# Second dense attention ahead of the first one's transposes, routed logits and q transposes at other quarters of the up product, one bank waited for

**Profile.** The page is one execution under the profiler, slowest core; times in us unless marked ns, Lnnn a source line. Parts: engine busy times, 40 slices in busy tenths (PEclk is TensorE's granted clock), DMA queues, the critical chain, the costliest instruction groups (busy, mean ns, idle before and its releaser), DMA issues.

```text
span 431.7 us, 6901 instructions
## 1 busy us (share of the span) xinstructions
PE 406.8 (94%) x2131; PEld 326.0 (76%) x2131; DVE 344.0 (80%) x738; ACT 161.6 (37%) x338; POOL 184.8 (43%) x225
## 2 busy tenths in 40 slices
PE   5999999999899999999998989989999999999996
PEld 1578777886778888888775868767887887887876
DVE  6778988889797999999999875987637637637796
ACT  2836556634324332332433321243453443442101
POOL 0054444423544654664661421172474474462211
PEclk9999999999999999999999989999999999999999
DMA  7999800242041032021222935035145245132933
GB/s 272 390 388 395 310 0 0 97 172 121 19 144 49 26 49 27 27 49 25 30 58 55 396 27 196 24 75 148 55 144 149 62 140 170 37 131 79 375 132 147
DMA packets 27089, 55.98 MB, mean 130 GB/s; under 512 B 6637, under 2 KB 7021, under 8 KB 26288
## 3 DMA queue, kind: packets, MB, share of 16 engines
q1 hardware_dynamic: 21712, 43.21, 30.7%
q0 software_dynamic: 4192, 10.26, 8.1%
q10 hardware_dynamic: 1152, 2.10, 1.3%
HBM read 40.70 MB, written 16.70 MB: 133 GB/s over the span
## 4 chain that ended last, share of the span: by engine, by line
PE 39%; DVE 31%; issue 11%; POOL 7%; ACT 6%; DMA 4%; SPq 0%; ACTq 0%; POOLq 0%; DVEq 0%
PE bank L1534 10%; PE bank L1712 3%; PE bank L1780 3%; DMA x_blk<-h_rows,meta_blk 3%; PE bank L1753 3%; PE bank L1754 2%; DVE bn L1024 2%; DVE den L1165 2%; ACT hT_hi L725 2%; DVE q_ksum L1163 2%; PE bank L1789 2%; POOL var_eps L539 2%; PE bank L1795 2%; PE bank L1790 2%; DVE h L1043 2%
## 5 line engine op out<-in xcount | busy, mean ns | idle before, releaser
L1534 PE MATMUL bank<-w_hi,hT_hi 128*128 128x512 f32 x188 | 55.3, 416 | 0.0
L1534 PE MATMUL bank<-w_lo,hT_hi 128*128 128x512 f32 x188 | 50.8, 392 | 0.1
L1534 PE MATMUL bank<-w_hi,hT_lo 128*128 128x512 f32 x188 | 50.6, 391 | 0.0
L539 POOL TENSOR_SCALAR var_eps<-mean_var 128x1 f32<-128x1 f32 x24 | 14.4, 599 | 78.1 <-DVE mean_var L1027 77.7
L1534 PEld LDWEIGHTS bank<-w_lo,hT_hi 128*128 128x128 f32 x188 | 35.2, 188 | 8.4 <-DVE w_lo L1052 0.5
L1534 PEld LDWEIGHTS bank<-w_hi,hT_lo 128*128 128x128 f32 x188 | 35.2, 188 | 8.0 <-DVE hT_lo L1048 0.3
L637 POOL DMA_INDIRECT parts<-y_blk,meta_blk x23 | 23.9, 1041 | 39.6 <-DVE y_blk L1287 36.0
L1534 PEld LDWEIGHTS bank<-w_hi,hT_hi 128*128 128x128 f32 x188 | 32.8, 189 | 6.2 <-issue 1.4
L560 POOL TENSOR_TENSOR k_acc<-k_acc,k_sb 128x512 f32<-128x512 f32 x14 | 24.3, 1738 | 24.0 <-DVE k_sb L1077 24.0
L1043 DVE SCALAR_TENSOR_TENSOR h<-h,rstd,mods 128x512 f32<-128x512 f32 x24 | 24.6, 1023 | 9.7 <-POOL rstd L541 9.3
L629 POOL DMA_INDIRECT x_blk<-h_rows,meta_blk x23 | 23.8, 1033 | 15.0 <-DMA meta_blk<-slots 9.5
(11 more groups left out here) (231 smaller groups left out, 1002.0 us busy)
## 6 DMA issues: line engine op xcount, KB each, us to landing
xq<-x SPq DMA_DIRECT2D x18, 256.0 KB, 4.1
wmod_raw<-wmod SPq DMA_DIRECT2D x4, 1024.0 KB, 15.0
part<-parts SPq DMA_DIRECT2D x16, 256.0 KB, 5.4
out<-xq SPq DMA_DIRECT2D x15, 256.0 KB, 2.6
wmod_raw<-wmod SPq DMA_DIRECT2D x4, 512.0 KB, 5.3
wo_f<-wo SPq DMA_DIRECT2D x2, 1024.0 KB, 10.9
wa_raw<-wa SPq DMA_DIRECT2D x1, 2048.0 KB, 17.2
wb_raw<-wb SPq DMA_DIRECT2D x1, 2048.0 KB, 19.9
```

Source lines behind the costliest of these rows:

```text
L539: nc.gpsimd.tensor_scalar(var_eps[:], mean_var[:, 1:2], LN_EPS, None, ALU.add).then_inc(var_ready, 1)
L1534: last = mm(dst, part[:, cols(k)], w_of(k), start=(part is hi and w_of is w_hi_of and k == 0), stop=(part is passes[2][0] and w_of is pass ...
```

**Old kernel.**

| what | before |
|---|---|
| median of 3 runs | 433.54 us |
| profiled execution, its own time | 433.75 us |
| span in the profile | 431.7 us |
| PE (TensorE matmul) busy | 406.8 us, 94% |
| DVE (VectorE) busy | 344.0 us, 80% |
| ACT (ScalarE) busy | 161.6 us, 37% |
| POOL (GpSimd) busy | 184.8 us, 43% |
| mean granted TensorE clock | 0.996 |

**Task.**

```python
mod = (_silu(c) @ wmod).reshape(2, 6, 1, 512)          # sa, ca, ga, sb, cb, gb; gates floored at 0.25
h = _layernorm(x) * (1 + ca) + sa
q = elu(h @ Wq.T) + 1; k = elu(h @ Wk.T) + 1; v = h @ Wv.T     # 16 heads of 32
kv = sum_t k v;  z = 1 / (q . sum_t k + 1e-6)
x = x + ga * ((q kv z) @ Wo.T)
h = _layernorm(x) * (1 + cb) + sb
logits = h / norm(h) @ router_w                         # 8 experts, the top 2 weighted
x = x + gb * sum_e combine[:, e] * (h @ Wa[e] @ Wb[e])  # Wa[e] 512x128, Wb[e] 128x512
```

**Patch.**

`attention(TG + 1)` is moved ahead of `transpose_h(dense(TG))`. In `experts_up(TG)` the routed logits `route(TG - 1)` come behind quarter 0 (before: quarter 1) and the dense logits behind quarter 1 (before: 2). In the dense steps `transpose_qz(i + 1)` comes behind quarter 2 (before: 1), and VectorE takes `rest_of_qz` behind `top2` (before: ahead of it). `end_rows(TG - 1)` moves behind `scale_up(TG)`, for which `ratio` gets two buffers. ScalarE makes `copy_h2T(TG - 1)` ahead of `square_sum(TG)`. `transpose_qz(0)` waits for one `m_ready` in place of four, and `times_q(TB)` then for three.

```diff
--- before.py
+++ after.py
@@ -204,7 +204,7 @@
     top_at = small("top_at", [P, 8], U32)
     top_at_f = small("top_at_f", [P, 2])
     gap = small("gap", [P, 1])
-    ratio = small("ratio", [P, 1])
+    ratio = [small(f"ratio{n}", [P, 1]) for n in range(2)]
     ratio_1 = small("ratio_1", [P, 1])
     before_it = small("before_it", [P, P])
     counting = small("counting", [P, 32], U32)
@@ -844,7 +844,7 @@
                     act.wait_ge(gap_ready, n + 1)
                 else:
                     act.wait_ge(combine_step, TOP2 * (n - TG) + 4)
-                nc.scalar.activation(ratio[:], gap[:], ACT.Exp).then_inc(ratio_ready, 1)
+                nc.scalar.activation(ratio[n % 2][:], gap[:], ACT.Exp).then_inc(ratio_ready, 1)
 
             def copy_logits_T(n):
                 act.wait_ge(logit_T_mm, n - TG + 1)
@@ -941,8 +941,8 @@
             split_hT(dense(TG))
             square_rows(TG - 1)
             store_rows(TG - 1)
+            copy_h2T(TG - 1)
             square_sum(TG)
-            copy_h2T(TG - 1)
             exp_gap(TG - 1)
             copy_logits_T(TG)
             square_sum(TG + 1)
@@ -1218,12 +1218,12 @@
                 if n >= ROWS:
                     dve.wait_ge(scattered[n % ROWS], 32 * (n // ROWS))
                 dve.wait_ge(ratio_ready, n + 1)
-                nc.vector.tensor_scalar(ratio_1[:], ratio[:], 1.0, None, ALU.add).then_inc(weight_step, 1)
+                nc.vector.tensor_scalar(ratio_1[:], ratio[n % 2][:], 1.0, None, ALU.add).then_inc(weight_step, 1)
                 nc.vector.tensor_copy(meta[:, n % ROWS, :, 0:2].bitcast(U32), token_no[:, :, n, :].rearrange("p j k -> p k j"))
                 dve.wait_ge(weight_step, 2 * n + 1)
                 nc.vector.reciprocal(meta[:, n % ROWS, 0, 2:3], ratio_1[:]).then_inc(weight_step, 1)
                 dve.wait_ge(weight_step, 2 * n + 2)
-                nc.vector.tensor_tensor(meta[:, n % ROWS, 1, 2:3], ratio[:], meta[:, n % ROWS, 0, 2:3],
+                nc.vector.tensor_tensor(meta[:, n % ROWS, 1, 2:3], ratio[n % 2][:], meta[:, n % ROWS, 0, 2:3],
                                         ALU.mult).then_inc(meta_ready, 1)
 
             def find_slots(n):
@@ -1326,15 +1326,16 @@
                 dve.wait_ge(combine_step, base + 2)
                 nc.vector.max_index(top_at[:], top[:], logits[:]).then_inc(combine_step, 1)
                 dve.wait_ge(combine_step, base + 3)
+                dve.wait_ge(ratio_ready, n)
                 nc.vector.tensor_tensor(gap[:], top[:, 1:2], top[:, 0:1], ALU.subtract).then_inc(combine_step, 1)
                 nc.vector.tensor_copy(top_at_f[:], top_at[:, 0:2]).then_inc(combine_step, 1)
 
                 dve.wait_ge(ratio_ready, n + 1)
-                nc.vector.tensor_scalar(ratio_1[:], ratio[:], 1.0, None, ALU.add).then_inc(combine_step, 1)
+                nc.vector.tensor_scalar(ratio_1[:], ratio[n % 2][:], 1.0, None, ALU.add).then_inc(combine_step, 1)
                 dve.wait_ge(combine_step, base + 6)
                 nc.vector.reciprocal(weight[:, 0:1], ratio_1[:]).then_inc(combine_step, 1)
                 dve.wait_ge(combine_step, base + 7)
-                nc.vector.tensor_tensor(weight[:, 1:2], ratio[:], weight[:, 0:1], ALU.mult).then_inc(combine_step, 1)
+                nc.vector.tensor_tensor(weight[:, 1:2], ratio[n % 2][:], weight[:, 0:1], ALU.mult).then_inc(combine_step, 1)
                 dve.wait_ge(combine_step, base + 8)
                 nc.vector.tensor_scalar(combine_0[:], expert_no[:], top_at_f[:, 0:1], weight[:, 0:1],
                                         ALU.is_equal, ALU.mult)
@@ -1392,13 +1393,13 @@
 
             def dense_step(i):
                 a, b, c, d = SLOTS.get(i, NO_SLOTS)
-                if i + 1 < NT:
-                    rest_of_qz(i + 1)
                 if i == TG + 2:
                     make_tables()
                 for n in FINISH.get(i, NO_SLOTS)[0]:
                     finish(n)
                 top2(i)
+                if i + 1 < NT:
+                    rest_of_qz(i + 1)
                 scale_up(i)
                 for s in a:
                     block_slot(s)
@@ -1456,9 +1457,9 @@
             find_slots(TG - 2)
             add_attention(TG + 1)
             norm_2(TG + 1, (lambda: choose(TG - 1),))
-            end_rows(TG - 1)
             top2(TG)
             scale_up(TG)
+            end_rows(TG - 1)
             rest_of_hT(dense(TG + 1))
             find_slots(TG - 1)
             normalise_q(TG + 2)
@@ -1652,7 +1653,7 @@
                     wait(pe, qzT_lo_ready, n)
                     wait(pe, h2T_ready, n - 1)
                 if n == 0:
-                    pe.wait_ge(m_ready, KC)
+                    pe.wait_ge(m_ready, 1)
                 for k in range(KC):
                     last = nc.tensor.transpose(t_ps[region(n)][:, cols(k)], qz[:, cols(k)], ident[:])
                 last.then_inc(qz_transposed, 1)
@@ -1752,7 +1753,7 @@
                     for j in range(NB):
                         mm(all_up_ps[j][:], hT_hi[:, cols(k)], wa_hi[:, k, cols(j, C)], start=(k == 0), stop=False)
                         mm(all_up_ps[j][:], hT_hi[:, cols(k)], wa_lo[:, k, cols(j, C)], start=False, stop=False)
-                    if k == 1 and before is not None:
+                    if k == 0 and before is not None:
                         before()
                     if k == at:
 
@@ -1855,7 +1856,7 @@
                         block_slot(s, i)
 
                 if i + 1 < NT:
-                    experts_up(i, midway=lambda: transpose_qz(i + 1, (hT_lo_ready, dense(i) + 1)))
+                    experts_up(i, late=lambda: transpose_qz(i + 1, (hT_lo_ready, dense(i) + 1)))
                 else:
                     experts_up(i)
                 if a:
@@ -1877,6 +1878,7 @@
             times_v(TB)
             transpose_h(TB + 1)
             transpose_qz(0)
+            pe.wait_ge(m_ready, KC - 1)
             times_q(TB)
             add_kv(TB, 0)
             pe.wait_ge(router_in, 16)
@@ -1893,13 +1895,13 @@
             attention(TG)
             transpose_qz(TG + 1, (qzT_lo_ready, TG + 1))
             next(last_q)
+            attention(TG + 1)
             pe.wait_ge(qzT_lo_ready, TG + 2)
             transpose_h(dense(TG))
-            attention(TG + 1)
             transpose_h2(TG - 1)
             pe.wait_ge(router_ready, 2)
             pe.wait_ge(wa_ready, 2 * TB)
-            experts_up(TG, before=lambda: route(TG - 1), at=2)
+            experts_up(TG, before=lambda: route(TG - 1))
             transpose_h(dense(TG + 1))
             pe.wait_ge(logits_ready, TG + 1)
             positions(TG - 1)
```

**Effect.** The edit hardly moved the run time (-0.49%).

The changed kernel took 430.96 us (median of 22 runs, 429.79 to 432.82) against 433.52 us before (22 runs, 431.61 to 435.35): ratio 0.9951, 95% interval 0.9940 to 0.9963, that is 2.6 us faster. The profiled execution took 429.79 us (span 427.9 us), the profiled one of before 433.75 us (span 431.7 us). In these two executions the gain is 3.8 us by the spans, more than between the medians: the profiled one of the changed kernel is the fastest of its 22.

What follows compares the result with a forecast made beforehand. TensorE, busy for 94% of the span, was taken to set the pace, so only waits could be won. The terms 0.8 + 2.5 + 0.8 = 4.1 us off 433.5 gave 429.4 us, range 426.8 to 432.8.

Steps and rivals of the forecast that it cites:

- the bank: Routed part: transposes of qz wait 1.1 us for the last of four banks but need one; about 0.8 us won.
- the dense steps: Dense steps: with q transposes one quarter later, qz should be ready each time; 2.5 us of 3.0 us of waits won.
- the passage: Routed to dense part: routing starts some 0.4 us earlier, the s_sb wait moves forward by 0.8 us, not won whole.
- still ahead of the lo pass of the attention: Dense steps: VectorE's rest of qz, behind the top-2 work, was still to precede the attention's lo pass; within the 2.5 us.
- The 3.0 us: Waits of the q transposes for qz, read as five places in the dense steps, 0.8 us at most each.
- the danger: Up product: a wait for the bank, with VectorE late on the scaled product, gives all back and adds 2 us, 435.5 us.

**Why the prediction was right in its range and wrong in one step.**

The forecast was 429.4 us, from 426.8 to 432.8 us, most likely a change of less than 1%. The kernel took 430.96 us, 0.5% less than before. Its sum had 0.8 us for the bank (the first q transposes wait for one bank of four), 2.5 us for the dense steps (q transposes one quarter later) and 0.8 us for the passage from the routed to the dense part. Put in alone, these parts measured 1.2 us, nothing clear of noise, and 1.5 us. So the largest term fell. That the time is inside the range all the same is in part luck: the two small terms came out above their size, and the range was wide.

**Main cause of the outcome.** In the two profiled executions the change takes 4.6 us of waiting and of lower clock off TensorE by 272 us, and gives 3.85 us of it back in the first dense step. There the rest of qz (the lo part of the transposed q, which VectorE makes) stands behind 3.0 us of block tables and 2.7 us of top-2 work, TensorE waits 2.0 us for it in the attention, and the matmuls behind run at half the clock for 3.5 us. With only this rest moved ahead of the top-2 work in that one step, the wait and the stretch were gone, TensorE was 3.8 us earlier, and the kernel took 427.65 us, ratio 0.9885 (0.9851 to 0.9919) in place of 0.9951.

**The step that failed.** Of the dense steps, where the q transposes come one quarter later, the prediction said that VectorE's rest of qz comes behind the top-2 work "and still ahead of the lo pass of the attention". That holds in the steps behind the first, and the next three won 0.8 to 1.2 us each (TensorE's lead over the kernel before was 0.73, then 1.7, 2.5 and 3.7 us). It does not hold in the first dense step, which alone has the tables in front of the top-2 work: the rest started at 276.71 us, and the lo pass wanted it at 275.48 us, 1.97 us ahead of its start at 277.45 us. The diff shows the line `make_tables()` between the old place and the new one. With the dense steps' part alone (q transposes one quarter later, the rest behind the top-2 work) the kernel took 432.69 us, ratio 0.9995 (0.9976 to 1.0014): of the 2.5 us counted for it nothing came out clear of noise.

The 3.0 us were also read wrongly as waits of five dense steps. Timeline of the kernel before, TensorE, the five places:

```profile
123.09 0.66 PE L1657 MATMUL bank<-ident,qz 128*128 128x128 f32 x4 [0.23 <-DVE qz L1173]
...
273.53 0.66 PE L1657 MATMUL bank<-ident,qz 128*128 128x128 f32 x4 [0.80 <-DVE qz L1173]
...
297.11 0.66 PE L1657 MATMUL bank<-ident,qz 128*128 128x128 f32 x4 [0.65 <-DVE qz L1173]
...
329.58 0.66 PE L1657 MATMUL bank<-ident,qz 128*128 128x128 f32 x4 [0.66 <-DVE qz L1173]
...
362.02 0.66 PE L1657 MATMUL bank<-ident,qz 128*128 128x128 f32 x4 [0.66 <-DVE qz L1173]
```

The first lies in the routed part, which this part of the change does not touch; the dense steps have four, 2.8 us in all. The q transposes at 395.39 us, in the fifth dense step, did not wait for qz.

**The bank.** One bank to wait for in place of four was put at 0.8 us. In the changed kernel's trace it gives 1.0 us, kept through all routed steps; alone it measured 1.2 us (ratio 0.9973, 0.9959 to 0.9987), 0.65 us by runs that kept the full clock. Right.

**The passage** (second attention ahead of the transposes, logits one quarter earlier, row weights behind the scaled product). Foreseen: h's transposes about 1 us later, routing some 0.4 us earlier, row weights out of the way, 0.8 us in sum, and the wait for s_sb, the scaled product, moved and not won whole. The trace bears it out. Timeline of the changed kernel in the passage:

```profile
240.56 1.03 PE L1683 MATMUL bank<-router_raw,h2T_last 128*128 128x8 f32 x8 [0.97 <-DVE picked L1232]
...
242.40 0.23 DVE L1202 TENSOR_SCALAR logits<-bank,inv_norm 128x8 f32<-128x8 f32 x1
...
245.09 0.22 DVE L1319 TENSOR_SCALAR logit_lo<-bank,inv_norm 128x8 f32<-128x8 f32 x1
...
249.16 1.09 PE L1830 MATMUL bank<-ident,s_sb 128*128 128x128 f32 x8 [0.84 <-DVE s_sb L1352]
```

With the lead of 0.98 us from the bank taken off, h's transposes come 0.85 us later (237.39 to 237.26 us), the routed logits 0.57 us earlier (243.95 to 242.40), the dense top-2 work 1.06 us (247.13 to 245.09), and the transposes of s_sb 1.06 us (251.20 to 249.16). VectorE's idle time ahead of the routed logits is gone, as was said. What was named as the danger, a wait for the bank inside the up product, is there: 0.97 us for the picked slots and 0.15 us for the logits. In this execution no stretch at the lower clock follows it, and VectorE's chain ends the passage, so it costs nothing there. With the passage's part alone, which took 1.5 us off (ratio 0.9966, 0.9949 to 0.9983), the profiled execution had its stretch at half the clock right behind this wait.

**What the sum left out: the clock.** Before, TensorE ran from about 251 to 255 us at a granted clock of 0.57, behind its 1.9 us wait for s_sb; the transposes there took 1.97 us and take 1.09 us now. A wait was counted at its own length only, and the stretch at half the clock behind it is worth about as much again (1.4 us between runs of the kernel before with one stretch and with none, 433.78 and 432.36 us). In the profiled executions the change took the stretch from this place and made one at another. Over all runs it made them more frequent: going by the mean granted clock, the kernel before had none in 10 of 25 runs and one in 15, the changed kernel one in 16 of 22 and two in 6. At 1.2 to 1.4 us each, the distances between the medians of these groups, that is an estimated 0.8 to 0.9 us a run, lost and not in the sum. The Trainium skill, "TensorE: Matmul & The Clock Gate", section "What's actually happening", says that a gate sets the array's clock by how busy the array has been recently. These traces agree as far as they go: each stretch at the lower clock (0.57 or 0.58 over 4 us) lies behind waits of TensorE of 1 to 2 us, but the execution with the dense steps' part alone had a 1.95 us wait and kept the full clock (1.00 in the 5 us behind it), and the one with the bank's wait alone shortened kept it behind the 1.9 us wait for s_sb (1.00 over its whole span). What decides between the two stays open.

**What to carry to other kernels.**

When an instruction moves behind other work on an in-order engine, add up what stands in front of it in every step that the code is unrolled to, the odd step first: here one step of five had 3 us of tables in the way, and it cost 3.85 us where the steps behind it won 3.0 us together. A wait of 2 us in which TensorE does nothing may cost twice its length, as a stretch at half the clock can follow; look at the granted clock behind each wait that a change makes or removes. When a wait is taken away by moving work, check the consumer's start against the new finish, not the old wait against zero.

**What was not expected of the hardware.**

A start 20 to 30 ns apart decided over a microsecond on VectorE. With the bank's wait alone shortened, VectorE's product of q (`xq<-exp_q,relu_q`) started just behind GpSimd's `wa_lo` (the lo part of expert weights) and took 1.81 us; in the changed kernel it started just ahead of it and took 0.69 us, and GpSimd's operation was the longer one. Timelines of the bank-alone kernel and of the changed kernel:

```profile
118.31 1.29 POOL L567 TENSOR_TENSOR wa_lo<-wa_raw,wa_hi 128x512 fp32r<-128x512 f32 x1
118.34 1.81 DVE L1082 SCALAR_TENSOR_TENSOR xq<-exp_q,relu_q 128x512 f32<-128x512 f32 x1 [0.19 <-ACT relu_q L753]
```

```profile
117.69 0.69 DVE L1082 SCALAR_TENSOR_TENSOR xq<-exp_q,relu_q 128x512 f32<-128x512 f32 x1 [0.18 <-ACT relu_q L753]
117.71 1.83 POOL L567 TENSOR_TENSOR wa_lo<-wa_raw,wa_hi 128x512 fp32r<-128x512 f32 x1
```

In these two cases the one that starts first keeps its pace and the other takes longer: 1.29 or 1.83 us on GpSimd, 0.69 or 1.81 us on VectorE. The second ends 0.55 us (VectorE) or 1.16 us (GpSimd) after the first has ended, a little less than it takes when it is first, as if it had waited for most of the other. In the bank-alone execution this took back what the shorter wait had given: the first q transposes came 0.44 us behind those of h (111.89 and 112.33 us; before 111.28 and 113.02 us, 1.74 us), but the next ones 11.80 us behind them (123.69 us), as before (123.09 us, 11.81 us). That the two share their way into SBUF is tested by no experiment here. The Trainium skill, "GPSIMD Engine Reference", section "1. Specifications", says that the SBUF interfaces are shared with VectorE, with contention for VectorE instructions that have two SBUF inputs. Both operations have two such inputs, and the durations above agree.
